# Group norm and a depthwise 5x5 convolution: another order of the setup, and the last quad stored by halves

## The diff under test

The selection matrix and the taps lie in four row tiles of 32 partitions (eight rows used in each), in slot 4 alone; each tile makes a quarter of the period matmuls into a PSUM bank of its own, in five turns of eight. The totals of quad 0's sums come after the third turn, those of its squares after the last, and those of quad 1's sums apart from them. VectorE makes the sums of quads 1 and 2 by reductions; ScalarE goes from quad 0's squares to its root and normalizing. The constants and images 1 and 3 of quad 0 are loaded through ScalarE's queue, and SyncE's queue waits for the period matmuls only before slot 4. The last quad is stored in halves of four channels, two images of the second half through ScalarE's queue.

```diff
+TURNS = NJ // (2 * QR)
...
-def preact_conv(nc, x, taps, tap_select, band_mask, out):
+def preact_conv(nc, x, taps, band_mask, out):
...
-        scratch = xt[0:TAPS, SLOTS - 2:SLOTS].rearrange("p k c w -> p (k c w)")
-        select_t = scratch[:, 0:NJ * P].rearrange("t (j k) -> t j k", j=NJ)
-        taps_t = scratch[:, NJ * P:NJ * P + C]
+        scratch = xt[:, SLOTS - 1].rearrange("p c w -> p (c w)")[:, 0:TURNS * 2 * P + C]
+        tap_rows = [slice(q * BLK, q * BLK + TAPS) for q in range(QR)]
...
         bands_zeroed = sem("bands_zeroed")
-        period_made = sem("period_made")
+        period_made = [sem(f"period_made{q}") for q in range(QR)]
...
+        def load(engine, t, b):
+            for q in QUADRANTS:
+                engine.dma_start(image(t, b)[q * BLK:(q + 1) * BLK], x_q[t // QUADS, t % QUADS, b, q])\
+                    .then_inc(loaded[t % SLOTS][b], 16)
+        def store_half(engine, b, half):
+            c = slice(half * CG // 2, (half + 1) * CG // 2)
+            for q in QUADRANTS:
+                engine.dma_start(out_q[G - 1, QUADS - 1, b, q][:, c], image(T - 1, b)[q * BLK:(q + 1) * BLK, c])\
+                    .then_inc(stored[b], 16)
...
         def _(sp):
-            def load(t, b):
-                for q in QUADRANTS:
-                    sp.dma_start(image(t, b)[q * BLK:(q + 1) * BLK], x_q[t // QUADS, t % QUADS, b, q])\
-                        .then_inc(loaded[t % SLOTS][b], 16)
+            def reload(t, b):
+                if t + SLOTS < T:
+                    sp.wait_ge(stored[b], (t + 1) * 16 * QR)
+                    load(sp, t + SLOTS, b)
...
-            def reload(t, b):
-                if t + SLOTS < T:
-                    sp.wait_ge(stored[b], (t + 1) * 16 * QR)
-                    load(t + SLOTS, b)
-            sp.dma_start(select_t, tap_select).then_inc(consts_in, 16)
-            sp.dma_start(taps_t, taps).then_inc(consts_in, 16)
-            sp.dma_start(mask[:, :], band_mask).then_inc(consts_in, 16)
             for t in range(SLOTS):
-                if t == SLOTS - 2:
-                    sp.wait_ge(period_made, NJ)
+                if t == SLOTS - 1:
+                    for q in range(QR):
+                        sp.wait_ge(period_made[q], 2 * TURNS)
                 for b in range(QB):
-                    load(t, b)
-            for t in range(T):
+                    if t > 0 or b % 2 == 0:
+                        load(sp, t, b)
+            for t in range(T - 1):
...
+            for half in range(2):
+                sp.wait_ge(added, (T - 1) * CG + (half + 1) * CG // 2)
+                for b in range(QB if half == 0 else QB // 2):
+                    store_half(sp, b, half)
             for b in range(QB):
-                sp.wait_ge(stored[b], T * 16 * QR)
+                sp.wait_ge(stored[b], (T + 1) * 16 * QR)
...
                             pe.nop(nofuse=True)
-                    total(rows, what, t + 3)
+                    total(rows, what, t + 4)
...
-            pe.wait_ge(consts_in, 48)
-            for j in range(NJ):
-                if j >= 4 and j % 2 == 0:
-                    pe.wait_ge(period_kept, j // 2 - 1)
-                nc.tensor.matmul(wide[:, j // 2 % 2, j % 2 * C:(j % 2 + 1) * C], select_t[:, j, :], taps_t,
-                                 start=True, stop=True).then_inc(period_made, 1)
-            pe.wait_ge(ones_set, 2)
-            pe.wait_ge(sum_made, QB)
-            total(lower, slice(1, 2), 1)
-            total(upper, slice(1, 2), 1)
+            pe.wait_ge(consts_in, 16 * (QR + 1))
+            for turn in range(TURNS):
+                for k in range(2):
+                    for q in range(QR):
+                        if turn > 0 and k == 0:
+                            pe.wait_ge(period_kept, (turn - 1) * QR + q + 1)
+                        chosen = scratch[tap_rows[q], (turn * 2 + k) * P:(turn * 2 + k + 1) * P]
+                        nc.tensor.matmul(wide[:, q, k * C:(k + 1) * C], chosen, scratch[tap_rows[q], TURNS * 2 * P:TURNS * 2 * P + C],
+                                         start=True, stop=True).then_inc(period_made[q], 1)
+                if turn == 2:
+                    pe.wait_ge(ones_set, 2)
+                    pe.wait_ge(sum_made, QB)
+                    total(lower, slice(1, 2), 1)
+                    total(upper, slice(1, 2), 1)
             pe.wait_ge(square_made, QB)
+            total(lower, slice(0, 1), 2)
+            total(upper, slice(0, 1), 2)
             pe.wait_ge(sum_made, 2 * QB)
-            total(lower, slice(0, 2), 2)
-            total(upper, slice(0, 2), 2)
+            total(lower, slice(1, 2), 3)
+            total(upper, slice(1, 2), 3)
...
                 act.wait_ge(loaded[j % SLOTS][b], ((t - j) // SLOTS + j // SLOTS + 1) * 16 * QR)
-                if not isinstance(t, int) or t >= 2:
-                    act.wait_ge(totals_made, t - 1)
+                if not isinstance(t, int) or t > 0:
+                    act.wait_ge(totals_made, t + 1)
...
             def make_mean(t, j):
-                act.wait_ge(totals_made, t + 1)
+                act.wait_ge(totals_made, t + 1 if isinstance(t, int) and t == 0 else t + 2)
...
             def take_root(t, j):
-                act.wait_ge(totals_made, t + 2)
+                act.wait_ge(totals_made, t + 2 if isinstance(t, int) and t == 0 else t + 3)
...
+            for q in range(QR):
+                act.dma_start(scratch[tap_rows[q]], taps[q]).then_inc(consts_in, 16)
+            act.dma_start(mask[:, :], band_mask).then_inc(consts_in, 16)
+            load(act, 0, 1)
+            load(act, 0, 3)
...
                 squares(0, 0, b)
+            take_root(0, 0)
             for b in range(QB):
-                sum_x(1, 1, b)
-            after_event(-1, -1)
+                normalize(0, 0, b)
+            make_mean(1, 1)
+            for b in range(QB):
+                squares(1, 1, b)
             in_steps(act, after_event, 5, 2 * SLOTS, 3)
+            act.wait_ge(added, T * CG)
+            for b in range(QB // 2, QB):
+                store_half(act, b, 1)
...
-            pool.wait_ge(consts_in, 48)
+            pool.wait_ge(consts_in, 16 * (QR + 1))
...
-            for k in range(SLOTS - 2):
+            def sum_of(t, b):
+                dve.wait_ge(loaded[t][b], 16 * QR)
+                dve.wait_ge(totals_made, 2 * t - 1)
+                nc.vector.tensor_reduce(sums[:, 1, b:b + 1], image(t, b), mybir.AxisListType.XY, ALU.add)\
+                    .then_inc(sum_made, 1)
+            for k in range(SLOTS - 1):
                 clear_gaps(k)
-            dve.wait_ge(consts_in, 48)
-            for j in range(0, NJ, 2):
-                dve.wait_ge(period_made, j + 2)
-                made = wide[:, j // 2 % 2, 0:2 * C].rearrange("p (j c) -> p c j", j=2)
-                nc.vector.tensor_copy(periods[:, :, j:j + 2], made).then_inc(period_kept, 1)
-            for k in range(SLOTS - 2, SLOTS):
-                clear_gaps(k)
+            for turn in range(TURNS):
+                for q in range(QR):
+                    dve.wait_ge(period_made[q], turn * 2 + 2)
+                    at = (turn * QR + q) * 2
+                    made = wide[:, q, 0:2 * C].rearrange("p (j c) -> p c j", j=2)
+                    nc.vector.tensor_copy(periods[:, :, at:at + 2], made).then_inc(period_kept, 1)
+            clear_gaps(SLOTS - 1)
+            sum_of(1, 0)
             scale_of(0)
+            for b in range(1, QB):
+                sum_of(1, b)
+            sum_of(2, 0)
...
                 to_patches(0, 0, p)
+            for b in range(1, QB):
+                sum_of(2, b)
...
                         s[NEG.index(at), e, r, q, wi] = -1.0
-    return s.reshape(TAPS, NJ, P)
+    return s.reshape(TAPS, TURNS, QR, 2, P).transpose(2, 0, 1, 3, 4).reshape(QR, TAPS, TURNS * 2 * P)
...
-        "taps_dram": _np.ascontiguousarray(_np.asarray(L0_conv_weight).reshape(-1, TAPS + 1)[:, 1:].T),
-        "tap_select_dram": tap_selection(),
+        "taps_dram": _np.concatenate([
+            tap_selection(),
+            _np.repeat(_np.asarray(L0_conv_weight).reshape(-1, TAPS + 1)[:, 1:].T[None], QR, axis=0)], axis=2),
```

## The program it belongs to

```python
def reference(x, weight):              # x [16, 256, 128, 128], weight [256, 1, 3, 3], float32
    # group norm: 32 groups of 8 channels, over (8, 128, 128), eps 1e-5
    g = x.reshape(16, 32, 8, 128, 128)
    m = jnp.mean(g, axis=(2, 3, 4), keepdims=True)
    s = jnp.var(g, axis=(2, 3, 4), keepdims=True)
    v = ((g - m) / jnp.sqrt(s + 1e-5)).reshape(x.shape)
    # 5x5 depthwise kernel: 8 weights at POS, the same negated at NEG, the rest zero
    tap = weight.reshape(256, 1, 9)[:, :, 1:]
    k = jnp.zeros((256, 1, 25)).at[:, :, POS].set(tap).at[:, :, NEG].set(-tap)
    return x + depthwise_conv(v, k.reshape(256, 1, 5, 5), padding=2)
```

## Where the time went without the edit

| | us |
|---|---|
| three runs | 2198.48, 2199.9, 2203.06 (median 2199.9) |
| profiled execution | 2200.69 |
| its span | 2198.9 |
| PE busy | 2141.8 (97%) |
| DVE busy | 1868.0 (85%) |
| ACT busy | 1875.3 (85%) |
| POOL busy | 1494.4 (68%) |
| packets of SyncE's hardware DMA queue | 98.5% of 16 engines' span |

### One profiled run, no edit

How to read it: one execution, slowest core, us unless ns; L and a number is a source line. 1 busy time by engine, 2 the same in 40 slices (tenths; PEclk the granted TensorE clock), 3 DMA queues, 4 the chain that set the end, 5 groups by cost and what they waited for, 6 DMA issues and landing times.

```text
span 2198.9 us, 74115 instructions
## 1 busy us (share of the span) xinstructions
PE 2141.8 (97%) x25688; PEld 1557.5 (71%) x25688; DVE 1868.0 (85%) x2723; ACT 1875.3 (85%) x3074; POOL 1494.4 (68%) x1285
## 2 busy tenths in 40 slices
PE   6899999999999999999999999999999999999997
PEld 5577777777777777777777777767777777777775
DVE  2788888888888888888888888888888888888886
ACT  3988888888888888888888888889889889889881
POOL 1477766777766777766777767777767777667775
PEclk9999999999999999999999999999999999999998
DMA  9499999999999999999999999999999999999995
GB/s 170 108 244 253 250 257 253 252 254 254 254 255 252 254 252 260 252 252 255 253 253 255 254 255 255 251 253 256 252 251 256 250 253 255 252 255 251 256 250 149
DMA packets 1114422, 538.50 MB, mean 245 GB/s; under 512 B 65697, under 2 KB 1114281, under 8 KB 1114281
## 3 DMA queue, kind: packets, MB, share of 16 engines
q1 hardware_dynamic: 1114288, 537.32, 98.5%
HBM read 268.62 MB, written 268.44 MB: 244 GB/s over the span
## 4 chain that ended last, share of the span: by engine, by line
PE 36%; POOL 36%; issue 22%; ACT 2%; SPq 2%; POOLq 1%; DVE 1%; DMA 1%; ACTq 0%; DVEq 0%
POOL xt L417 31%; PE wide L208 26%; PE crossed L215 8%; POOL bands L411 4%; PE wide L308 2%; PE totals L272 1%; SPq L159 1%; POOLq L415 1%; SPq L165 1%; ACT unused L348 1%; ACT u L366 1%; DMA xt<-x_dram 0%; ACT unused L334 0%; DVE patches L459 0%; DVE z L476 0%
## 5 line engine op out<-in xcount | busy, mean ns | idle before, releaser
L208 PE MATMUL wide<-patches,bands 64*64 64x480 f32 x12288 | 1937.7, 572 | 10.3 <-DVE patches L459 8.1
L417 POOL TENSOR_TENSOR xt<-xt,z 128x532 f32<-128x532 f32 x1024 | 1337.1, 1322 | 654.5 <-DVE z L476 653.8
L208 PEld LDWEIGHTS wide<-patches,bands 64*64 64x64 f32 x12288 | 980.6, 132 | 244.0 <-issue 28.1
L215 PE MATMUL crossed<-patches,bands 64*64 64x128 f32 x12288 | 989.3, 273 | 14.2 <-DVE z L476 2.5
L215 PEld LDWEIGHTS crossed<-patches,bands 64*64 64x64 f32 x12288 | 751.7, 132 | 311.1 <-issue 265.7
L467 DVE STREAM_TRANSPOSE z<-wide 128x960 f32<-128x960 f32 x512 | 605.8, 1183 | 195.0 <-PE wide L208 180.7
L459 DVE STREAM_TRANSPOSE patches<-u 128x1216 f32<-128x1216 f32 x512 | 718.7, 1404 | 6.9 <-ACT u L366 6.9
L348 ACT ACTIVATE unused<-xt,minus_mean 128x1024 f32<-128x1024 f32 x512 | 588.8, 1150 | 22.0
L366 ACT ACTIVATE u<-xt,shift,scale 128x1024 f32<-128x1024 f32 x512 | 594.4, 1232 | 2.0 <-DVE shift L448 1.4
L334 ACT ACTIVATE unused<-xt 128x1024 f32<-128x1024 f32 x512 | 543.9, 1062 | 43.0 <-DMA xt<-x_dram 25.1
L476 DVE STREAM_TRANSPOSE z<-crossed 64x256 f32<-64x256 f32 x1024 | 458.5, 448 | 45.7 <-PE crossed L215 9.9
(11 more groups left out here) (20 smaller groups left out, 144.7 us busy)
## 6 DMA issues: line engine op xcount, KB each, us to landing
xt<-x_dram SPq DMA_DIRECT2D x2048, 128.0 KB, 3.2
out_dram<-xt SPq DMA_DIRECT2D x2048, 128.0 KB, 2.7
xt<-tap_select_dram SPq DMA_DIRECT2D x1, 160.0 KB
xt<-taps_dram SPq DMA_DIRECT2D x1, 8.0 KB
mask<-band_mask_dram SPq DMA_DIRECT2D x1, 15.0 KB
```

What stands on the lines that cost most here:

```text
L208: return nc.tensor.matmul(wide[halves[half], (j * CG + c) % WIDES, 0:WIDE * BLK], weights(c, rows, shift, half), moving(j, c, rows, shift) ...
L215: return nc.tensor.matmul(crossed[halves[1 - half], (j * PAIRS + c // 2) % CROSSINGS, at:at + CROSSED * BLK], weights(c, rows, shift, half ...
L417: nc.gpsimd.tensor_tensor(result, result, z[:, c % ZR, :, 0:OUTW], ALU.add).then_inc(added, 1)
```

## Timing with the edit

The kernel now needs 1.2% less time.

| | before | after |
|---|---|---|
| median of the runs, us | 2199.19 (2197.43 to 2203.06) | 2173.48 (2172.82 to 2175.09) |
| ratio | | 0.9875, 95% interval 0.9863 to 0.9887 |
| profiled execution, us | 2200.69 | 2172.82 |
| its span, us | 2198.9 | 2170.2 |
| first main matmul at, us | 60.91 | 38.41 |

The change made the kernel 25.7 us faster. The two traces are read here by three pieces: the start (up to GpSimd's first addition), the body (from there to the end of its last addition) and the tail. Of the 28.7 us between the spans the start gave 74.32 - 51.24 = 23.1 us, the body 2113.9 - 2111.0 = 3.0 us, the tail 10.64 - 7.98 = 2.7 us.

The account below looks back on a forecast made before the run. The prediction took a chain of setup steps to bound the start and the DMA queues the rest. It summed 25 us at the start and 4 us at the end to 29 us, forecasting 2171 us, range 2161 to 2185.

Parts of the forecast that it names:

- 25 us for the start: Setup: main matmuls begin at 30 to 38 us instead of 60.91, 23 to 31 us earlier; 25 us counted in the sum.
- 4 for the tail: End of the kernel: storing the last quad's first half sooner takes half of 2.1 MB, 4 us at 254 GB/s, off.
- what would then set the pace: Period matmuls in four row tiles: each turn costs 2.8 us of copies and up to 1.6 us of waiting matmuls.
- the copies of the five turns: Setup: five turns take 14 to 22 us and end at 21 to 29 us if the constants land at 7 us.
- 8.8: Last copy to first main matmul: 1.6 us gaps and sum, 1.1 scale, 4.6 normalizing, 1.5 patches; 8.8 us.
- 5.0 us of ScalarE's sums: Setup: quad 1's four sums, 5.0 us before the second totals, leave the path; about 1.1 us on VectorE is added.
- the DMA queues: Body: said to bound the kernel after the setup, busy all the time from 1000 to 1500 us at 254 GB/s.
- the forecast's rival: Body: shifted stores and loads cost 1.6% of its rate, 34 us over 2100 us, giving 2205 us; slower 0.03.

## Looking back

### Why the prediction was right, and where its terms were off

**The main cause.** The kernel is 25.7 us faster by the medians, mainly because its main matmuls begin 22.5 us earlier, at 38.4 us instead of 60.9: the first addition comes 23.1 us earlier, and the stores behind the last addition end 2.7 us sooner. On a second pair of traces from another chip the first addition came 23.5 us earlier, and the spans differed by 32.2 us. The prediction took 25 us for the start, 4 for the tail and forecast 2171 us; the time was 2173.48, inside its range of 2161 to 2185. Both terms were too large, by about 2 and 1.3 us, and the body (from the first addition to the last), put at no change, became shorter in the traces, by 3.0 us here and 6.2 on the other chip. That the sum of 29 us lies so close to the 28.7 us between the spans is therefore partly luck.

**What brought the start forward.** Mostly the four row tiles: with all 40 period matmuls in one tile and nothing else changed, the main matmuls began 15 us later. The kernel then took 15.5 us (spans) to 17 us (medians) more than one with four tiles on the same chip; that one stores the last quad whole, and the 2.6 us which this costs are taken off. One turn of eight matmuls took 2.09 us in four tiles and 6.95 us in one. The prediction saw what would then set the pace: the four copies out of PSUM, and behind the last of them a wait for matmuls, together 2.8 to 4.4 us a turn; it was 2.49 us of copies and 1.35 of waiting, 3.84. The Trainium skill, "TensorEngine Tiling (Array Packing)", section "Performance Considerations" under "PSUM Bottleneck", warns that tiling speeds up TensorE but not the emptying of PSUM; the trace agrees: the matmuls of a turn fell from 6.95 to 2.09 us, and its copies still took 2.49. By the kernel's order of matmuls, the second one of every tile stands behind the first of the fourth tile, which waits for the fourth copy; whether another order would save the 1.35 us was not run. The order of the totals and sums brought the rest: with one row tile, totals behind all turns and quad 1's sums on ScalarE, the main matmuls began at 61.0 us, as before the change.

**The step that mis-sized the start.** The prediction let the copies of the five turns end at 21 to 29 us, and its 25 us stand for an end at about 27 us (60.9 - 25 - 8.8). They ended at 29.1 us, the far end, and 9.3 us rather than 8.8 followed. Part of it is a wait the sum did not have: TensorE stops before the fourth turn for the sums of quad 0, whose last image is summed at 18.5 us, 3.2 us later than before the change, since two images now share the DMA engines with the other queue's loads. It cost 1.6 us. The constants also landed at 7.6 us, where the prediction had 7. With constants and images on SyncE's queue alone the last sum started at 15.7 us and the main matmuls at 35.6. The Trainium skill, "DMA: Bandwidth & Descriptors", section "Issuing engines are not separate DMA queues", says that transfers started by different engines run on the same 16 DMA engines and interleave; the trace agrees: image 1, on the second queue, was summed at 13.4 us, where it had been 10.4.

**Quad 1's sums.** The prediction had 5.0 us of ScalarE's sums come off the path and 1.1 us of VectorE's come on. Put back on ScalarE, with nothing else changed, they moved the first main matmul by 1.17 us (and the kernel was still 5.0 us faster, by its body): with the matmuls short, ScalarE is done with the squares at 26.05 us and waits until 28.26 for totals behind the last turn, and VectorE's own sum of 1.16 us stands before the scale. So the 5.0 us are not saved on top of the shorter matmuls; what they, or the order of the totals, are worth behind the long ones was not run alone.

**The tail.** Storing by halves was to save 4 us, half of the last quad's bytes at 254 GB/s. It saved 2.7 us here and 2.5 on another chip; with the last quad stored whole the tail was 10.6 us again. The step that failed is pricing the tail by bytes alone: SyncE's queue took 11.76 us to issue its 24 half-size stores, 0.49 us each, so that the 16 of the first half, begun at 2156.65 us, kept it until about 2164.5, after the last addition had ended at 2162.22. From 2157 to 2162 us the DMA engines moved 178 GB/s and not 254. That the issue sets the tail is read from these times; no run changed the issue alone.

**What bounds the body.** The prediction said the DMA queues, from their full share and 254 GB/s. That was wrong as a pace: with an eighth of the bytes left out the rate fell to 222 GB/s, no load was late any more, and the kernel still took 2176.59 us. What does set the period of 16.5 us a quad is argued only. TensorE is busy 496 of 500 us, and from 1000 to 1500 us VectorE waited 44 us for it and GpSimd 148 us for VectorE, which speaks for TensorE; VectorE, busy 438 us, is not excluded, as no run shortened the work of either. The DMA side has hardly any slack, though: in nine of eleven traces ScalarE waited for loads, from 8 to 36 us in all, and the body grew from 2111.0 us with none to 2122.0 with 36.3. In the kernel with fewer bytes the body was 2114.9 us, 2 to 5 us below three other variants of the changed kernel on that chip.

**Is the shift kept?** In the large. With the old setup chain put back (one row tile, totals behind all turns, quad 1's sums on ScalarE) the main matmuls began 23.7 us later and the kernel took 17.7 us more than the changed one on the same chip, whose body was 3.9 us the longer of the two; beside the kernel before, on two chips, the spans gained 3.0 and 6.2 us in the body on top of the start. So the forecast's rival, that a shifted phase of loads and stores would cost the body, is real in kind but small, within 10 us either way, not 34.

**What the start does not explain.** On the chip of the old chain the kernel before took 2208.77 us, the changed one 2178.72 and the old chain 2196.46. A kernel that starts its main matmuls as late as before was thus still 12.3 us faster than the kernel before. Of this 2.5 us are the tail and about 1 us the first addition. The rest, some 8 us, must lie in the body: from the runs' spans (median 2207.0), and the start and tail of the kernel before on other chips (74.4 and 10.7 us), its body there is estimated at 2122 us, against 2113.6 in the trace of the old chain. Which part of the change does this was not run alone; the old chain kept the loads through two queues, slot 3 loaded without waiting for the matmuls, and quad 2's sums on VectorE. What decides how often loads come late is open as well: the setup with the earliest start (35.6 us) had the longest body of the changed kernels (2120.1 us), and, on another chip, the one with quad 1's sums on ScalarE one of the shortest (2111.8).

### What to carry to other kernels

Read the setup as a chain of its own, and expect time saved there to arrive at the end, give or take some us by which the body itself changes. When two gains shorten chains that run side by side, price each with the other already made: here 5.0 us of sums were worth 1.2 at the start once the matmuls were short. Putting back only the step that is held to be the cause, and comparing with the kernel before on the same chip too, shows what else the change did. A DMA share of 100% does not say that DMA sets the pace; a run with bytes taken away can tell.

### What had not been expected

- Half-size stores were issued no faster one by one: 24 of 64 KB took 11.76 us on SyncE's queue, 0.49 us each, and in the body 12 stores of 128 KB took about 6.2 us, 0.52 us each. As 128 KB in 0.52 us are 252 GB/s, the rate may hold back those in the body; at the end, at 178 GB/s, it does not look so.
- The body of one and the same kernel differed between chips, 2111.0, 2117.5 and 2115.8 us after the change, 2113.9 and 2122.0 before it. A small change of the setup moved it as much (2117.5 to 2111.8 us on one chip), and it went with ScalarE's waiting for loads, except where bytes were left out (2114.9 us with none).
